# Turning x of every second pair on VectorE, with the cn transfers, and a new order of TensorE's blocks

### Which function is being tuned?

```python
def _cma(x1, x2, ...):            # called for (x, ctx) and (x, fside)
    x1n, x2n = _ln(x1, ...), _ln(x2, ...)
    q, k, v = x1n @ Wq + bq, x2n @ Wk + bk, x2n @ Wv + bv
    attn = softmax(einsum('bqe,bke->bqk', q, k) * scale)
    return einsum('bqk,bke->bqe', attn, v) @ Wo + bo
output = out_a + out_v + x
return _ln(output, ln_g, ln_b) @ fc_W + fc_b + output
```

### Which lines change?

For the eleven pairs 10, 12, ... 30, x is no longer turned by TensorE. VectorE turns its 32 x 32 blocks right after those of cn of the pair before, both go to the scratch and back in the same transfers, which are twice as large for these pairs, and ScalarE and GpSimd make the high and the low part out of the turned tile in SBUF. Loads, statistics, norm scalars and xn are made one period earlier, from periods 3, 4, 5 and 6 on, with rings of 10 and 5 buffers instead of 8 and 4. In the periods 4 to 29 TensorE does f and y ahead of u, VectorE turns cn ahead of the low part of ac, and ScalarE normalises y ahead of taking u. The turned yn goes to the bank that cn's turn used in the first two pairs. In the diff, transform, project and dense hold the matmuls of u, y and f as they were.

```diff
@@ -38,9 +38,13 @@
 P = 128
 WARM_UP = 12
 RING = 4
+RAW_RING = 5
 CN_RING = 6
-X_RING = 8
+X_RING = 10
 TURNED_ON_PE = 2
+LOADS_AHEAD, STATS_AHEAD, SCALARS_AHEAD, XN_AHEAD = 3, 4, 5, 6
+X_TURNED_FROM, X_TURNED_EVERY = 10, 2
+SETTLED = 4
 
 
 def xattn_kernel(nc, x, ctx_in, fside, w_q, w_kv, w_o, fc_w, vector_cols, bias_rows, out):
@@ -77,7 +81,7 @@
             return es.enter_context(nc.semaphore(name))
 
 
-        scratch = nc.dram_tensor("scratch", [2, P, 4, P], FP32, kind="Internal").ap()
+        scratch = nc.dram_tensor("scratch", [2, P, 4, 2 * P], FP32, kind="Internal").ap()
         ident = sb("ident", [P, P])
         mean_dt = sb("mean_dt", [P, P])
         mean_dc = sb("mean_dc", [P, P])
@@ -117,10 +121,10 @@
 
 
         x_ring = sb("x_ring", [P, X_RING, 2, DT])
-        raw = sb("raw", [P, RING, 2, 2, P])
+        raw = sb("raw", [P, RAW_RING, 2, 2, P])
         cn = sb("cn", [P, CN_RING, 2, 2, P])
-        turned = sb("turned", [P, 2, 4, 4, 32])
-        mixed = sb("mixed", [P, 2, 4, 4, 32])
+        turned = sb("turned", [P, 2, 4, 8, 32])
+        mixed = sb("mixed", [P, 2, 4, 8, 32])
         y = sb("y", [P, RING, 2, DT])
         stats = sb("stats", [P, 2, 4, 2, 3])
         last_bn = sb("last_bn", [P, 2, 6])
@@ -130,7 +134,7 @@
         mean_rstd = sb("mean_rstd", [P, 2, 8])
         rstd = sb("rstd", [P, RING, 8])
         offset = sb("offset", [P, RING, 8])
-        xn = sb("xn", [P, 2, 2, DT])
+        xn = sb("xn", [P, 2, KT, 2, P])
         xT_hi = [sb(f"xT_hi{s}", [P, KT, 2 * P], F32R) for s in range(2)]
         xT_lo = [sb(f"xT_lo{s}", [P, KT, 2 * P], F32R) for s in range(2)]
         cT = sb("cT", [P, 2, 2, 2, P])
@@ -206,9 +210,35 @@
                 before.get(t, lambda: None)()
                 period(t)
 
+        def ahead(t, usual, since):
+
+            if t < since:
+                return (t + usual,)
+            return (t + usual, t + usual + 1) if t == since else (t + usual + 1,)
+
         def y_chain(p):
 
-            return p + 5
+            return p + 5 if p + 2 <= SCALARS_AHEAD else p + 6
+
+        def x_turned(p):
+
+            return X_TURNED_FROM <= p < PAIRS and (p - X_TURNED_FROM) % X_TURNED_EVERY == 0
+
+        def turns_of_x(p):
+
+            return sum(not x_turned(q) for q in range(p + 1))
+
+        def turned_x(p):
+
+            return mixed[:, (p - 1) % 2, :, 4:8, :].rearrange("p i m c -> p m i c")
+
+        def blocks(p):
+
+            return 8 if x_turned(p + 1) else 4
+
+        def settled(t):
+
+            return SETTLED <= t < PAIRS - 2
 
         def mixes(p):
 
@@ -228,7 +258,7 @@
 
             if p >= PAIRS - 4:
                 return (bank_xT, bank_cT, bank_u, bank_xT)[p - (PAIRS - 4)]
-            return bank_ac
+            return bank_cT
 
         def is_last(p):
             return p == PAIRS - 1
@@ -254,27 +284,32 @@
 
             def load(p):
 
-                wait_pairs(sp, cn_ready, p - RING + 1)
+                wait_pairs(sp, cn_ready, p - RAW_RING + 1)
                 wait_pairs(sp, y_ready, p - X_RING + 1)
                 arrived = loaded[p % X_RING]
                 sp.dma_start(x_ring[:, p % X_RING], x_pairs[p]).then_inc(arrived, 16)
-                sp.dma_start(raw[:, p % RING, 0], c_pairs[p]).then_inc(arrived, 16)
-                sp.dma_start(raw[:, p % RING, 1], f_pairs[p]).then_inc(arrived, 16)
+                sp.dma_start(raw[:, p % RAW_RING, 0], c_pairs[p]).then_inc(arrived, 16)
+                sp.dma_start(raw[:, p % RAW_RING, 1], f_pairs[p]).then_inc(arrived, 16)
 
             def write_blocks(p):
 
                 sp.wait_ge(turned_ready, p + 1 - TURNED_ON_PE)
                 if p - 2 >= TURNED_ON_PE:
                     sp.wait_ge(mixed_in[p % 2], mixes(p - 2))
-                sp.dma_start(scratch[p % 2], turned[:, p % 2].rearrange("p j m c -> p j (m c)")).then_inc(written, 16)
+                m = blocks(p)
+                sp.dma_start(scratch[p % 2, :, :, 0:32 * m],
+                             turned[:, p % 2, :, 0:m, :].rearrange("p j m c -> p j (m c)")).then_inc(written, 16)
 
             def read_blocks(p):
 
                 sp.wait_ge(written, 16 * (p + 1 - TURNED_ON_PE))
                 wait_pairs(sp, s_done, p - 1)
+                if x_turned(p - 1):
+                    sp.wait_ge(xlo_ready, p)
+                m = blocks(p)
                 for j in range(4):
-                    sp.dma_start(mixed[32 * j:32 * j + 32, p % 2].rearrange("p i m c -> p i (m c)"),
-                                 scratch[p % 2, :, j, :].rearrange("(i p) n -> p i n", i=4)).then_inc(mixed_in[p % 2], 16)
+                    sp.dma_start(mixed[32 * j:32 * j + 32, p % 2, :, 0:m, :].rearrange("p i m c -> p i (m c)"),
+                                 scratch[p % 2, :, j, 0:32 * m].rearrange("(i p) n -> p i n", i=4)).then_inc(mixed_in[p % 2], 16)
 
             def store(p):
                 w = p % 2
@@ -291,8 +326,9 @@
                     read_blocks(t + 1)
                 if TURNED_ON_PE <= t + 2 < PAIRS:
                     write_blocks(t + 2)
-                if is_pair(t + 6):
-                    load(t + 6)
+                for p in ahead(t, 6, LOADS_AHEAD):
+                    if is_pair(p):
+                        load(p)
                 if is_pair(t - 4):
                     store(t - 4)
 
@@ -371,12 +407,25 @@
 
             pool.wait_ge(half_made, 1)
 
+            def x_low(p):
+                pool.wait_ge(xhi_ready, p + 1)
+                pool.wait_ge(xlo_ready, p)
+                pool.tensor_tensor(flat(xT_lo[p % 2]).rearrange("p (m i c) -> p m i c", m=4, i=4), turned_x(p),
+                                   flat(xT_hi[p % 2]).bitcast(FP32).rearrange("p (m i c) -> p m i c", m=4, i=4),
+                                   ALU.subtract).then_inc(xlo_ready, 1)
+
             def period(t):
                 if t == 0:
                     normalise_attn(t)
-                norm_scalars(t + 3, 0 if is_pair(t + 3) else 6, 8 if is_pair(t - 2) else 6)
+                for k in ahead(t, 3, SCALARS_AHEAD):
+                    y_pair = t - 2 if is_pair(t - 2) and k == y_chain(t - 2) else None
+                    first, after = (0 if is_pair(k) else 6), (6 if y_pair is None else 8)
+                    if first < after:
+                        norm_scalars(k, first, after, y_pair)
                 if t == 1:
                     normalise_attn(t)
+                if x_turned(t + 1):
+                    x_low(t + 1)
                 if is_pair(t + 3):
                     normalise_c(t + 3)
                 if 2 <= t < PAIRS - 1:
@@ -434,9 +483,15 @@
                 act.activation(flat(yT_hi[v]), yT_bank(t - 3)[:, :], ACT.Copy).then_inc(yhi_ready, 1)
 
             def xn_high(t, v):
-                act.wait_ge(xT_done, t + 1 + 1)
-                wait_pairs(act, u_done, t + 1 - 1)
-                act.activation(flat(xT_hi[v]), bank_xT[:, :], ACT.Copy).then_inc(xhi_ready, 1)
+                p = t + 1
+                wait_pairs(act, u_done, p - 1)
+                if x_turned(p):
+                    act.wait_ge(mixed_in[(p - 1) % 2], mixes(p - 1))
+                    act.activation(flat(xT_hi[v]).rearrange("p (m i c) -> p m i c", m=4, i=4), turned_x(p),
+                                   ACT.Copy).then_inc(xhi_ready, 1)
+                else:
+                    act.wait_ge(xT_done, turns_of_x(p))
+                    act.activation(flat(xT_hi[v]), bank_xT[:, :], ACT.Copy).then_inc(xhi_ready, 1)
 
             def take_attnT(t, v):
                 act.wait_ge(pT_done, t - 1 + 1)
@@ -448,13 +503,16 @@
                 wait_pairs(act, s_done, t + 1 - 1)
                 act.activation(flat(cT[:, v]), bank_cT[:, :], ACT.Copy).then_inc(cT_ready, 1)
 
-            def normalise_x(t):
-                w, r = t % 2, (t + 2) % RING
-                act.wait_ge(norm_ready, t + 2 + 1)
-                wait_pairs(act, xT_done, t + 2 - 1)
+            def normalise_x(p):
+                w, r = p % 2, p % RING
+                act.wait_ge(norm_ready, p + 1)
+                if x_turned(p - 2):
+                    act.wait_ge(turned_ready, p - 3 + 1 - TURNED_ON_PE)
+                elif p >= 2:
+                    act.wait_ge(xT_done, turns_of_x(p - 2))
                 for b in range(2):
-                    last = act.activation(xn[:, w, b, :], x_ring[:, (t + 2) % X_RING, b, :], ACT.Identity,
-                                          bias=offset[:, r, b:b + 1], scale=rstd[:, r, b:b + 1])
+                    last = act.activation(xn[:, w, :, b, :], x_ring[:, p % X_RING, b, :].rearrange("p (k c) -> p k c", k=KT),
+                                          ACT.Identity, bias=offset[:, r, b:b + 1], scale=rstd[:, r, b:b + 1])
                 last.then_inc(xn_ready, 1)
 
             def ac_high(t, v):
@@ -520,19 +578,21 @@
                     make_o_hi()
                 if 0 <= t + 1 < TURNED_ON_PE:
                     take_cT(t, v)
-                if is_pair(t + 2) and not early:
```

(104 more changed lines are left out.)

### What did one profiled run look like?

How to read it: one execution, slowest core, us unless ns; L and a number is a source line. 1 busy time by engine, 2 the same in 40 slices (tenths; PEclk the granted TensorE clock), 3 DMA queues, 4 the chain that set the end, 5 groups by cost and what they waited for, 6 DMA issues and landing times.

```text
span 262.8 us, 6702 instructions
## 1 busy us (share of the span) xinstructions
PE 253.8 (97%) x2134; PEld 248.2 (94%) x2134; DVE 219.6 (84%) x415; ACT 201.0 (76%) x566; POOL 167.0 (64%) x322
## 2 busy tenths in 40 slices
PE   7799989999999999999999999999999999999995
PEld 7686879999999999999999999999999999999884
DVE  3586888888888899988888899988888889776784
ACT  3667777887777877898777877898777877787741
POOL 1588896767766666676776666676776666633240
PEclk9999999999999999999999999999999999999999
DMA  5985454466665555656666465556665643332104
GB/s 165 339 233 158 121 172 112 134 177 202 201 195 176 162 173 162 181 160 202 200 195 186 139 193 166 174 170 189 202 200 178 178 139 112 120 111 92 44 0 159
DMA packets 58500, 43.18 MB, mean 164 GB/s; under 512 B 4705, under 2 KB 54625, under 8 KB 58466
## 3 DMA queue, kind: packets, MB, share of 16 engines
q1 hardware_dynamic: 58466, 42.77, 54.2%
HBM read 26.49 MB, written 16.25 MB: 163 GB/s over the span
## 4 chain that ended last, share of the span: by engine, by line
PE 87%; POOL 4%; DVE 3%; DMA 2%; ACT 1%; issue 1%; SPq 1%; DVEq 0%; POOLq 0%
PE bank_s L903 10%; PE bank_ac L943 10%; PE bank_y L978 6%; PE bank_u L958 5%; PE bank_y L973 5%; PE bank_u L963 5%; PE bank_u L959 5%; PE bank_f L885 5%; PE bank_y L974 5%; PE bank_f L873 5%; PE bank_f L872 5%; PE bank_pT L834 5%; PE bank_xT L917 5%; PE bank_ac L855 4%; POOL cn L361 2%; DMA raw<-in_fside 2%
## 5 line engine op out<-in xcount | busy, mean ns | idle before, releaser
L369 POOL TENSOR_TENSOR attn<-exps,inv_sum 128x512 f32<-128x512 f32 x31 | 32.3, 1042 | 45.7 <-DVE inv_sum L625 45.7
L361 POOL TENSOR_SCALAR cn<-raw,rstd,offset 128x128 f32<-128x128 f32 x128 | 56.6, 456 | 3.2
L348 POOL TENSOR_TENSOR rstd<-var_eps,minus_half 128x8 f32<-128x8 f32 (+2 forms) x36 | 53.6, 1490 | 2.8
L469 ACT ACTIVATE exps<-bank_s,neg_max 128x128 f32<-128x128 f32 x128 | 45.2, 372 | 1.3 <-DVE neg_max L609 1.3
L434 ACT ACTIVATE yT_hi<-bank_ac 128x512 fp32r<-128x512 f32 x28 | 16.7, 598 | 33.8 <-PE bank_ac L855 33.8
L456 ACT ACTIVATE xn<-x_ring,offset,rstd 128x256 f32<-128x256 f32 x64 | 35.1, 606 | 2.5 <-POOL offset L352 2.5
L483 ACT ACTIVATE yn<-y,offset,rstd 128x256 f32<-128x256 f32 x63 | 35.1, 623 | 2.0 <-POOL offset L352 2.0
L958 PE MATMUL bank_u<-xT_hi,m_hi 128*128 128x256 f32 x128 | 35.7, 302 | 0.0
L943 PE MATMUL bank_ac<-attnT,cn 128*128 128x128 f32 x256 | 34.0, 276 | 0.4 <-ACT attnT L444 0.4
L973 PE MATMUL bank_y<-o_hi,acT_hi 128*128 128x256 f32 x126 | 32.9, 284 | 0.2 <-ACT acT_hi L463 0.2
L959 PE MATMUL bank_u<-xT_hi,m_lo 128*128 128x256 f32 x128 | 33.0, 281 | 0.0
(11 more groups left out here) (153 smaller groups left out, 698.9 us busy)
## 6 DMA issues: line engine op xcount, KB each, us to landing
x_ring<-in_x SPq DMA_DIRECT2D x32, 256.0 KB, 2.8
out<-result SPq DMA_DIRECT2D x31, 256.0 KB, 3.4
scratch<-turned SPq DMA_DIRECT2D x30, 256.0 KB, 2.0
mixed<-scratch SPq DMA_DIRECT2D x120, 64.0 KB, 2.7
raw<-in_ctx SPq DMA_DIRECT2D x32, 128.0 KB, 2.8
raw<-in_fside SPq DMA_DIRECT2D x32, 128.0 KB, 3.3
wq<-in_Wq SPq DMA_DIRECT2D x2, 256.0 KB, 3.0
wkv<-in_Wkv SPq DMA_DIRECT2D x2, 256.0 KB, 5.0
```

Source lines behind the costliest of these rows:

```text
L348: pool.tensor_tensor(rstd[:, r, cols], var_eps[:, w, cols], minus_half[:, cols], ALU.pow).then_inc(rstd_done, 1)
L361: last = pool.tensor_scalar(cn[:, p % CN_RING, a, b, :], raw[:, r, a, b, :], rstd[:, r, i:i + 1], offset[:, r, i:i + 1], ALU.mult, ALU.add)
L469: last = act.activation(exps[:, w, i, :], bank_s[:, i * P:(i + 1) * P], ACT.Exp, bias=neg_max[:, w, i:i + 1], accum_out=exp_sum[:, w, i:i ...
```

### What were the times without the change?

| | before |
| --- | --- |
| median time of three runs | 264.9 us |
| profiled execution's own time | 264.92 us |
| its span in the profile | 262.8 us |
| TensorE matmul (PE) busy | 253.8 us, 97% |
| TensorE weight load (PEld) busy | 248.2 us, 94% |
| VectorE (DVE) busy | 219.6 us, 84% |
| ScalarE (ACT) busy | 201.0 us, 76% |
| GpSimd (POOL) busy | 167.0 us, 64% |
| chain of waits that ended last | PE 87%, POOL 4%, DVE 3%, DMA 2% |
| DMA | 43.18 MB, mean 164 GB/s |

### Did it help?

The kernel now needs 0.57% less time.

The changed kernel takes 263.32 us (median of 20 runs, 262.81 to 264.74) against 264.75 us before (20 runs, 264.19 to 266.45). The ratio is 0.9943 with a 95% interval of 0.9929 to 0.9958: 1.4 us faster, where 3.8 us were forecast.

A forecast was written before the change was run, and what follows sets the result against it. The prediction took TensorE to bound the steady stretch. From 264.9 us it took 4.8 for eleven x blocks, added 0.8 for waits and 0.2 for filling: 261.1 us, range 259.7 to 263.8.

The forecast's parts named there:

- TensorE is the bound, and each block of x taken out is 0.44 us: Steady stretch, 120 to 150 us: TensorE busy all 30.00 us; eleven x blocks of 0.44 us removed save 4.8 us.
- Only 0.07 us, the wait for attnT, is lost in a shortened period: Shortened periods: attnT has 0.37 us of slack against 0.44 taken away; about 0.07 us lost each, 0.8 in all.
- VectorE's sum stays the same in these periods, because it loses the low part of x and gains a turn: VectorE in the shortened periods: loses x's low part (0.69 us), gains a turn of x priced at 0.69 us.
- Filling the longer lead costs a few tenths: One-off extra load, statistics, scalars and xn for the longer lead: may cost a few tenths, 0.2 us in the sum.
- Rearranging a full TensorE gives nothing: Moving f and y before u and turned yn to a free bank: only rearranges a full TensorE, gives nothing by itself.
- The way to slower: VectorE's turns precede ac's low part; y waits 0.69 us in 26 rearranged periods: 17.9 us added, 278.0 us; slower 0.12.

### Why was the prediction right in direction and wrong in size?

The forecast was 3.8 us faster: 4.8 for eleven blocks of x taken off TensorE, less 0.8 for waits in the shortened periods, less 0.2 for filling the longer lead, and nothing for the new order. Measured were 1.4 us (263.32 against 264.75).

The main cause of the measured gain is the part that I had valued at nothing: the new order of the blocks together with the free bank for the turned yn. (The order changes on TensorE, VectorE and ScalarE at once; no run parts the three.) With order and bank alone, no x turned on VectorE and no longer lead, the kernel took 263.32 us, as the whole change does; every period from pair 4 on (from one pair's scores to the next) took 7.31 instead of 7.36 us, 26 times 0.05 = 1.3 us. The turn of x on VectorE won another 2.0 us, and the longer lead it needs cost 2.0 us, so that the purpose of the change came out at about zero. That the direction was right is therefore luck: without the 1.3 us of order and bank, the terms measured here leave a gain of about 0.1 us.

- *TensorE is the bound, and each block of x taken out is 0.44 us.* Right about the bound and the block. Without the turn, with the rest of the change, the kernel took 265.32 us; with it 263.32. So eleven blocks brought 2.0 us, not 4.8 less 0.8.
- *Only 0.07 us, the wait for attnT, is lost in a shortened period.* The wait is there as forecast: the block that multiplies the turned attention (attnT) by cn loads 0.96 us after the scores instead of 0.89. But a second one was missed: u now stands last but one in TensorE's period, so uT, the copy of u that ScalarE makes for the scores, comes just before them, and without x in between the scores wait 0.09 us for it. A third, of 0.01 to 0.04 us, stands in y, which waits for the low part of ac behind VectorE's turn of x. A shortened period and the one after it take 14.39 us together; with the same order and no turned x they take 2 x 7.31 = 14.62. That is 0.23 us won of 0.44, or 0.2 us given back per turned pair, 2.3 us in all instead of 0.8.
- *VectorE's sum stays the same in these periods, because it loses the low part of x and gains a turn.* Right in ten periods, and wrong in the first. The turn is made two periods ahead of the low part that it replaces, so in the first such period VectorE does both. TensorE waited 0.48 us for the low part of ac, and the period took 7.86 us. With the turning begun one turned pair later, this moved by two periods: 7.88 us in the period of pair 9, and 7.31 in that of pair 7.
- *Filling the longer lead costs a few tenths.* This is the step that failed most. One extra set of statistics, norm scalars and xn was priced as if it fell into idle time. Each was put ahead of work that TensorE waits for in the same period: TensorE stood still for 0.90, 0.39 and 0.19 + 0.20 us, and the three periods, those of pairs 4, 5 and 6, took 8.19, 7.72 and 7.81 us. With this work left out for one pair the kernel took 261.48 us and the three periods 7.31 us each; with the lead added to order and bank alone it took 265.32 instead of 263.32 us. The lead costs 1.8 to 2.0 us.
- *Rearranging a full TensorE gives nothing.* This failed too. TensorE showed 30.00 busy us in 30 before, and shows the same with order and bank alone, in periods shorter by 0.05 us. The Trainium skill, page "Perfetto Trace Analysis", section "Identifying the Most-Contended Engine", warns that matmul busy time is no good measure of the distance to the limit and names two others instead, the share of peak arithmetic (MFU) and the busy share of the weight loads. The warning agrees with this case; the weight loads do not help here, since they too were busy for 30.00 of 30 us in both kernels.
- *The way to slower: y waits one turn (0.69 us) in every rearranged period.* It came to pass once, in the period with both the first turn and the low part of x, with 0.48 us; without the low part of x in the same period y lost at most 0.04 us to the turn (1.46 us instead of 1.42).

The terms together, against the forecast of -3.8: order and bank -1.3, filling +1.7, first turn +0.5, waits in shortened periods +1.5 beyond the 0.8. That gives -1.4 us, as measured.

Neither half of the new order is worth much alone: with the free bank and the old order the kernel took 264.62 us (period 7.35), with the new order and ac's bank 264.66 us (7.33 to 7.38). The order shortens the blocks with either bank, but with the shared one ac starts 0.03 us later behind the scores in 25 of the 26 periods, 0.92 us instead of 0.89. This fits with a wait of ac for the low part of yn in the same bank, which the free bank takes away; no line names it, so it is not shown. The Trainium skill, page "Perfetto Trace Analysis", section "Optimizing Tensor Performance", advises that independent groups of matmuls go through different PSUM banks, so that emptying one overlaps the next; the pair of runs agrees, 264.66 us with the shared bank and 263.32 with the free one under the new order. Why the blocks of the new order are shorter at all is open: the 0.05 us lie in pieces of up to 0.02 us in f, u, y and the turn of yn (f takes 1.42 us instead of 1.44), with no wait shown.

### What carries over to other kernels?

A one-off filling of a longer pipeline is paid where each engine's extra piece stands ahead of what the bound engine waits for in that period: a second set of statistics, 1.3 us on VectorE, cost TensorE 0.90 us. Price it by the work behind it, not by the engine's idle share. When a block is taken out of a full engine, look at every operand whose slack it provided, on both sides of the block, and in the order after the change. Time a change's parts alone: here a side measure brought the whole gain, and the main one and its price cancelled.

### What did the hardware show that I had not expected?

GpSimd's low part of x, 128 x 512 elements out of two SBUF tiles, takes 1.30 us (11 times, 1.29 to 1.31), where its product of 512 elements with a broadcast, by which I had priced it, takes 1.04; which of the operands, the order in which they are read or the output type makes the difference was not tried. It did no harm: in one such period GpSimd's product for the attention ends at 119.61 us, and TensorE loads it at 119.93. But little room is left, since GpSimd waits for the reciprocals before this product in only four of the eleven periods, 0.16 to 0.17 us in three of them.

The doubled scratch transfers (DMA share 0.75 instead of 0.58 from 120 to 150 us, 512 KB landing in 3.0 us where 256 KB took 2.0 before and 2.8 in the same kernel) delayed nothing that the traces show.
